# Preparing the normalised attention: chunks unrolled, the next chunk's bias adds inside the stack, squares on ScalarE

## The edit

All three engines run the four chunks as unrolled code. TensorE's projection of chunk c + 2 follows the stack transposes of chunk c and waits for the gate and for the bias adds (`qkv_taken`) of the chunk before it; normalised rows go three chunks ahead, and the empty fifth chunk is gone. The biased queries and keys alternate between two buffers (`qk_of`). VectorE adds the biases of chunk c + 1 between the query half and the key half of chunk c's stack. The squares move to ScalarE (`cos_square`), and its square root for chunk c + 1 stands after the second of the four takes of chunk c.

```diff
--- before.py
+++ after.py
@@ -867,20 +867,27 @@
 
 
             pe.wait_ge(wb_in, WB_IN)
-            def project(c):
+            def cos_project(c):
                 transposed(2, c)
+                if c > 0:
+                    pe.wait_ge(gate_taken, c)
                 pe.matmul(ps[7][0:HID, :], b_wg1[:, :], xnT[:, :], start=True, stop=True).then_inc(gate_psum, 1)
+                if c > 0:
+                    pe.wait_ge(qkv_taken, NC + c)
                 project_qkv(b_wqkv)
 
             front(2, 0)
-            project(0)
+            cos_project(0)
             front(2, 1)
-            with pe.Fori(0, NC - 1) as c:
-                project(c + 1)
+            cos_project(1)
+            front(2, 2)
+            for c in range(NC):
                 transpose_cos(0, c)
-                front(2, c + 2)
-            transpose_cos(0, NC - 1)
-            front_left(2)
+                if c + 2 < NC:
+                    cos_project(c + 2)
+                if c + 3 < NC:
+                    front(2, c + 3)
+            pe.sem_inc(xT_psum, 1)
             pe.wait_ge(gmean_ready, 1)
             pe.matmul(ps[7][:, 0:1], b_wg2[:, :], gmean[:, :], start=True, stop=True).then_inc(glogit_psum, 1)
             pe.wait_ge(os_clear, 1)
@@ -1244,8 +1251,8 @@
 
             proto_layer(1, 0)
 
-            def take_cos(n, c):
-                for g in range(HG):
+            def take_cos(n, c, groups=range(HG)):
+                for g in groups:
                     act.wait_ge(stackT_psum, c * HG + (NC * HG * n + g + 1 + HG))
                     act.activation(KQ[:, g, :, bass.ds(c * CT, CT)],
                                    ps[5 + g % 2].bitcast(F16).rearrange("p (a t) -> p a t", a=2), ACT.Copy).then_inc(kq_ready, 1)
@@ -1266,16 +1273,30 @@
                 act.activation(cz[0:HID, 0, :], ps[7][0:HID, :], ACT.Gelu, bias=b_bg1[:, 0:1],
                                accum_out=gsum[:, bass.ds(c, 1)]).then_inc(gate_taken, 1)
 
+            def cos_square(c):
+                act.wait_ge(qk_biased, NC + c + 1)
+                act.activation(qk_sq, qk_of[c % 2], ACT.Square).then_inc(qk_squared, 1)
+
             front(2, 0)
             gates(0)
             front(2, 1)
+            cos_square(0)
             root(NC)
-            with act.Fori(0, NC - 1) as c:
-                gates(c + 1)
-                take_cos(0, c)
-                front(2, c + 2)
-                root(c + (NC + 1))
-            take_cos(0, NC - 1)
+            gates(1)
+            front(2, 2)
+            for c in range(NC):
+                more = c + 1 < NC
+                if more:
+                    cos_square(c + 1)
+                take_cos(0, c, range(0, HG // 2))
+                if more:
+                    root(NC + c + 1)
+                take_cos(0, c, range(HG // 2, HG))
+                if c + 2 < NC:
+                    gates(c + 2)
+                if c + 3 < NC:
+                    front(2, c + 3)
+            act.sem_inc(xT_ready, 1)
             act.wait_ge(glogit_psum, 1)
             act.wait_ge(gneg_ready, 1)
             act.activation(gexp[:, 0:1], ps[7][:, 0:1], ACT.Exp, scale=-1.0, bias=gneg[:, 0:1])
@@ -1458,25 +1479,6 @@
             steps.done(dve.tensor_scalar(lanef[:, :], lanef[:, :], 3.0, None, ALU.is_le))
             steps.done(dve.tensor_tensor(weigh[:, ROUNDS - 1:ROUNDS], weigh[:, ROUNDS - 1:ROUNDS], lanef[:, :], ALU.mult))
             dve.wait_ge(wa_in, WA_IN)
-
-            def take_qkv(n, c, bias, v):
-
-                dve.wait_ge(qkv_psum, c + (NC * n + 1))
-                for j in range(2):
-                    steps.mark(dve.tensor_tensor(b4(qk[:, j, :]), b4(ps[2 + j]), rep(bias[:, j * D:(j + 1) * D], TPC), ALU.add))
-                steps.mark(dve.tensor_tensor(v[:, :, :, 0:DH], ps[4].rearrange("p (t h d) -> p t h d", t=TPC, h=H),
-                                             rep(bias[:, 2 * D:3 * D], TPC).rearrange("p t (h d) -> p t h d", h=H), ALU.add))
-                steps.wait()
-
-            def head_norms(n, c, op, guard):
-
-                steps.done(dve.tensor_tensor(qk_sq, qk, qk, ALU.mult))
-                dve.tensor_reduce(n2[:, :], qk_sq.rearrange("p a (g d) -> p (a g) d", d=DH), AX, ALU.add).then_inc(qk_norm2, 1)
-                dve.wait_ge(qk_norm, c + (NC * n + 1))
-                steps.done(dve.tensor_scalar(nrm[:, :], nrm[:, :], guard, None, op))
-                steps.done(dve.reciprocal(nrm[:, :], nrm[:, :]))
-                return dve.tensor_tensor(qk.rearrange("p a (g d) -> p (a g) d", d=DH), qk.rearrange("p a (g d) -> p (a g) d", d=DH),
-                                         col(nrm[:, :], DH), ALU.mult)
 
             def stack_cos(n, c, q, k, scale):
 
@@ -1711,24 +1713,66 @@
             for m in (cos_q, cos_k):
                 steps.done(dve.memset(m[:, :, 3 * DH:32], 0.0))
             dve.tensor_scalar(gneg[:, :], b_gcol[:, 1:2], -1.0, None, ALU.mult).then_inc(gneg_ready, 1)
-            def normed(c):
-                take_qkv(1, c, b_bqkv, vaug[:, bass.ds(c * TPC, TPC), :, :])
-                front(2, c + 1)
-                steps.done(head_norms(1, c, ALU.max, 1e-12))
-
-            def stacked(c):
-                stack_cos(0, c, qk[:, 0, :], qk[:, 1, :], S_COS)
+            def cos_take(c):
+                heads = qk_of[c % 2]
+                dve.wait_ge(qkv_psum, NC + c + 1)
+                steps.mark(dve.tensor_tensor(b4(heads[:, 0, :]), b4(ps[2]), rep(b_bqkv[:, 0:D], TPC), ALU.add))
+                dve.tensor_tensor(b4(heads[:, 1, :]), b4(ps[3]), rep(b_bqkv[:, D:2 * D], TPC), ALU.add).then_inc(qk_biased, 1)
+                dve.tensor_tensor(vaug[:, c * TPC:(c + 1) * TPC, :, 0:DH], ps[4].rearrange("p (t h d) -> p t h d", t=TPC, h=H),
+                                  rep(b_bqkv[:, 2 * D:3 * D], TPC).rearrange("p t (h d) -> p t h d", h=H), ALU.add).then_inc(qkv_taken, 1)
+
+            def cos_sums(c):
+                steps.wait()
+                dve.wait_ge(qk_squared, NC + c + 1)
+                dve.tensor_reduce(n2[:, :], qk_sq.rearrange("p a (g d) -> p (a g) d", d=DH), AX, ALU.add).then_inc(qk_norm2, 1)
+
+            def cos_inverse(c):
+                dve.wait_ge(qk_norm, NC + c + 1)
+                steps.done(dve.tensor_scalar(nrm[:, :], nrm[:, :], 1e-12, None, ALU.max))
+                steps.done(dve.reciprocal(nrm[:, :], nrm[:, :]))
+
+            def cos_scaled(c):
+                heads = qk_of[c % 2].rearrange("p a (g d) -> p (a g) d", d=DH)
+                dve.wait_ge(qk_biased, NC + c + 1)
+                steps.done(dve.tensor_tensor(heads, heads, col(nrm[:, :], DH), ALU.mult))
+
+            def cos_stack(c, a):
+                if a == 0:
+                    dve.wait_ge(stackT_psum, HG * c + HG)
+                halves = (cos_q, cos_k)[a].rearrange("p g (r d) -> p g r d", d=DH)
+                high = halves[:, :, 0:2, :] if a == 0 else halves[:, :, 0:3:2, :]
+                src = qk_of[c % 2][:, a, :].rearrange("p (g d) -> p g d", d=DH)
+                steps.done(dve.tensor_scalar(high, src.unsqueeze(2).broadcast_to([P, TPC * H, 2, DH]), S_COS, None, ALU.mult))
+                ins = dve.scalar_tensor_tensor(halves[:, :, 2 - a, :], src, S_COS, halves[:, :, 0, :], ALU.mult, ALU.subtract)
+                if a == 0:
+                    steps.mark(ins)
+                else:
+                    ins.then_inc(stack_ready, 1)
+                    dve.wait_ge(stack_ready, c + 1)
+
+            front(2, 0)
+            cos_take(0)
+            front(2, 1)
+            cos_sums(0)
+            cos_inverse(0)
+            front(2, 2)
+            cos_scaled(0)
+            for c in range(NC):
+                more = c + 1 < NC
+                cos_stack(c, 0)
+                if more:
+                    cos_take(c + 1)
+                cos_stack(c, 1)
                 dve.tensor_copy(scrap[:, :], nrm[:, 0:1]).then_inc(v_ready, 1)
-
-            front(2, 0)
-            normed(0)
-            with dve.Fori(0, NC - 1) as c:
-                steps.enter(c, 10)
-                stacked(c)
-                normed(c + 1)
-            steps.leave(NC - 1)
-            stacked(NC - 1)
-            front_left(2)
+                if more:
+                    cos_sums(c + 1)
+                if c + 3 < NC:
+                    front(2, c + 3)
+                if more:
+                    cos_inverse(c + 1)
+                    cos_scaled(c + 1)
+            dve.wait_ge(qkv_taken, 2 * NC)
+            dve.sem_inc(xn_ready, 1)
 
             dve.wait_ge(gate_taken, NC)
             steps.done(dve.tensor_reduce(gmean[:, :], gsum[:, :], AX, ALU.add))
```

## The computation

```
x = layernorm(x)
Q, K, V = heads(x @ Wq.T + bq), heads(x @ Wk.T + bk), heads(x @ Wv.T + bv)
Qn = Q / max(norm(Q), 1e-12);  Kn = K / max(norm(K), 1e-12)
attn = softmax(Qn @ Kn.T / sqrt(8))
h = gelu(x @ Wg1.T + bg1);  gate = sigmoid(mean(h @ Wg2.T + bg2))
out = (attn @ V * sigmoid(g) * gate) @ Wo.T + bo
```

## The kernel as it stood

| | |
|---|---|
| median of 3 runs | 2142.67 us (2141.48 to 2142.83) |
| profiled execution | 2141.66 us |
| its span | 2139.6 us |
| busy in the span: TensorE, VectorE, ScalarE | 1751.2, 1310.7, 1372.6 us |
| the part that the diff touches, from the first normalised rows to the last takes | 204.7 to 271.0 us |
| busy in that part: TensorE, VectorE, ScalarE | 37.19, 43.56, 32.78 us |
| share of full TensorE clock granted in that part | 0.76 |

### Its profile

The page is one execution under the profiler, slowest core; times in us unless marked ns, Lnnn a source line. Parts: engine busy times, 40 slices in busy tenths (PEclk is TensorE's granted clock), DMA queues, the critical chain, the costliest instruction groups (busy, mean ns, idle before and its releaser), DMA issues.

```text
span 2139.6 us, 32662 instructions
## 1 busy us (share of the span) xinstructions
PE 1751.2 (82%) x12810; PEld 739.9 (35%) x12810; DVE 1310.7 (61%) x2352; ACT 1372.6 (64%) x1842; POOL 33.7 (2%) x82
## 2 busy tenths in 40 slices
PE   5867588888888785694696769999999999997388
PEld 4546311111111264563464522222222222222356
DVE  5585700000000274576897888999898999982687
ACT  1113599999999842313474717777777777776266
POOL 2000000000000000010000000000000000000000
PEclk9979899999999987796798979999999999999589
DMA  1000000000000000001000000000000000000100
GB/s 52 1 15 0 0 1 1 1 1 1 1 1 1 1 5 1 1 2 40 1 0 6 2 0 1 1 1 1 1 1 1 1 1 1 1 1 7 33 1 20
DMA packets 10525, 11.11 MB, mean 5 GB/s; under 512 B 1984, under 2 KB 8480, under 8 KB 10400
## 3 DMA queue, kind: packets, MB, share of 16 engines
q1 hardware_dynamic: 10400, 9.36, 1.5%
HBM read 8.25 MB, written 1.05 MB: 4 GB/s over the span
## 4 chain that ended last, share of the span: by engine, by line
PE 52%; ACT 19%; DVE 17%; issue 11%; DMA 0%; DVEq 0%; ACTq 0%; SPq 0%
ACT BIG L1259 14%; PE banks L1116 12%; PE banks L1138 11%; PE banks L1126 6%; PE banks L1012 3%; PE banks L996 2%; DVE W4K L2056 2%; DVE BIG L1848 2%; PE banks L656 2%; PE banks L846 2%; ACT probs L1375 1%; PE banks L607 1%; PE banks L931 1%; PE banks L935 1%; PE banks L821 1%
## 5 line engine op out<-in xcount | busy, mean ns | idle before, releaser
L1375 ACT ACTIVATE probs<-banks 128x512 f32<-128x512 f32 x1024 | 529.5, 604 | 185.2 <-PE banks L1116 183.8
L2034 DVE TENSOR_REDUCE W4K<-banks 128x2 f32<-128x1024 f32 x472 | 556.2, 1220 | 64.6 <-PE banks L1126 64.6
L1259 ACT ACTIVATE BIG<-banks 128x1536 f32<-128x1536 f32 x342 | 459.4, 1592 | 2.6 <-PE banks L684 2.5
L1116 PE MATMUL banks<-BIG 128*128 128x512 f16 x1024 | 308.7, 385 | 3.6 <-DVE W4K L2056 2.5
L696 PE MATMUL banks<-BIG 128*32 128x512 f32 x2048 | 275.8, 611 | 6.0 <-DVE W4K L1689 5.6
L1138 PE MATMUL banks<-probs,W4K 128*32 128x512 f32 x2048 | 273.0, 605 | 0.8 <-ACT probs L1375 0.6
L684 PE MATMUL banks<-BIG 32*128 32x512 f16 x1024 | 134.3, 387 | 61.8 <-ACT BIG L1259 61.6
L1116 PEld LDWEIGHTS banks<-BIG 128*128 128x128 f16 x1024 | 81.4, 97 | 289.3 <-ACT probs L1375 249.6
L1689 DVE COPY W4K<-banks 128x512 f32<-128x512 f32 x16 | 11.1, 691 | 268.0 <-PE banks L696 268.0
L1126 PE MATMUL banks<-BIG 64*128 64x512 f16 x944 | 146.8, 385 | 0.6
L1328 ACT ACTIVATE W4K<-banks 128x1024 f32<-128x1024 f32 x64 | 65.4, 1021 | 100.2 <-PE banks L996 93.3
(11 more groups left out here) (338 smaller groups left out, 1979.4 us busy)
## 6 DMA issues: line engine op xcount, KB each, us to landing
BIG<-in_m_w SPq DMA_DIRECT2D x2, 1024.0 KB, 5.5
BIG<-W4K SPq DMA_DIRECT2D x64, 1.0 KB
out<-X SPq DMA_DIRECT2D x1, 1024.0 KB, 5.1
a_proj<-in_a_proj SPq DMA_DIRECT2D x16, 1.0 KB
BIG<-in_f_B SPq DMA_DIRECT2D x1, 256.0 KB, 2.8
BIG<-in_f_A SPq DMA_DIRECT2D x1, 256.0 KB, 3.0
a_proj<-in_r_wr SPq DMA_DIRECT2D x1, 256.0 KB, 2.8
W4K<-in_r_br SPq DMA_DIRECT2D x1, 256.0 KB, 3.0
```

The source lines that it names most:

```text
L1116: pe.matmul(ps[score_bank(m)], RK[:, head, kt * P:(kt + 1) * P], RQ[:, head, i % NC * CT:(i % NC + 1) * CT], start=True, stop=True).then_i ...
L1259: act.activation(cprobs[:, m % CRING:m % CRING + w, :], banks[:, m % (2 * CW):m % (2 * CW) + w, :], ACT.Exp, scale=1.0 / (S_COS * S_COS * ...
L1375: act.activation(probs[:, kt % 2, j, :], ps[score_bank(m)], ACT.Exp, scale=1.0 / (S_ROT * S_ROT * (DH + RD) ** 0.5)).then_inc(rexp_done, 1)
L2034: dve.tensor_reduce(mxp[:, b % 2, col0:col0 + TPC * NC + 1:TPC * NC], banks[:, bank:bank + 2, :], AX, ALU.max).then_inc(ring_taken, 1)
```

## Forecast, written ahead of the run

One chain per chunk, with no engine full, was taken to bound the preparation. Terms +4.0 (first stack), +2.4 (two periods) and -3.3 (last period) gave about +3 us: 2145.5 us, between 2141.5 and 2149.0 in 8 cases of 10.

## On the chip

| | before | after |
|---|---|---|
| median, 13 runs each | 2141.83 us | 2148.98 us |
| range of the runs | 2137.85 to 2144.80 | 2144.09 to 2156.23 |
| span of the profiled execution | 2139.6 us | 2147.2 us |
| preparation: first normalised rows to first exponential | 67.93 us | 72.32 us |

A forecast was written before the change was run, and what follows sets the result against it.

The forecast's parts named there:

- likeliest within 0.2%: Whole kernel: time within 0.2% of the kernel before, given chance 0.70; faster by over 0.2% was given 0.08.
- No engine is full, one chain per chunk bounds this part, and the projection enters it: Preparation ahead of the attention: one chain per chunk bounds it; the stack now waits for the next chunk's projection.
- the period of 13.1 us: Before the change, third chunk's first stack transposes (252.84) to the next chunk's (265.94), read with the projection off the path.
- The projection starts about 6.3 us after the stack: Two periods with a projection: it starts only after the previous chunk's fourth take, about 6.3 us after the stack.
- The periods cost about 1.2 us each: Two periods containing the projection: 15.6 us, about 14 at the higher clock, against 13.3 to 14.2; together +2.4 us.
- The first stack comes about 4 us later: Ahead of the first stack: squares queue behind a copy, one more normalisation (1.1) and bias adds (1.94); +4.0 us.
- The last period, without a projection, gains 3.3: Last period between stacks: having no projection, it shrinks to about 9.8 us, a term of -3.3 us.
- The root between the takes adds about 1.6 us ahead of the projection: ScalarE, between the takes: table load (1.28) and root (about 0.3) now come before the projection can start.
- If the projections come earlier: Other side, for the periods: they fall to VectorE's own work, about 11.9 us, time about 2139.5 us; no separate chance.
- over 0.2%: Whole kernel: slower than the kernel before by over 0.2%, given chance 0.22.

## Afterwards

### Why the prediction was right in kind and short in size

The main cause of the slower kernel: the change put the next chunk's projection on the chain that bounds the preparation, the first part of the attention, whose length is divided into periods from one chunk's stack transposes to the next's. The bias adds of chunk c + 1 now stand between the two halves of chunk c's stack, so the stack can't be finished before the projection is, and TensorE starts that projection, with its gate matmul, only after ScalarE's fourth take of chunk c - 1, 6.1 to 6.5 us after that chunk's stack transposes start. VectorE then waited 3.50 and 4.93 us for it, where before it waited for no projection but the first. The decisive number: with TensorE's wait for the fourth take moved behind the projection, and nothing else touched, the preparation fell from 72.7 to 64.3 us and the kernel from 2146.96 to 2139.89 us, below the 2141.95 of the kernel before. Part of that is the earlier start (2.5 and 2.1 us in the two periods) and part the clock at which the projection then ran (1.5 and 2.1 us); why the clock rose was not tested by itself.

Point by point, against a forecast of about 3 us slower, likeliest within 0.2%:

- *No engine is full, one chain per chunk bounds this part, and the projection enters it.* Right, though the period of 13.1 us from which the forecast read that the projection runs beside the chain holds none; the two that hold one bear it out, ending it 3.4 and 1.4 us ahead of the next stack. VectorE had less to do (37.5 us busy in the preparation against 43.5 before) and still finished later.
- *The projection starts about 6.3 us after the stack.* It started 6.28 and 6.10 us after it.
- *The periods cost about 1.2 us each.* This is the term that was mis-sized. They were put at 15.6 us at the low clock or about 14 at the high one, between the two in the sum; they measured 15.12 and 16.38, costing 1.8 and 2.2. The step that was short is the projection itself: it had been read at 2.94 and 3.99 us, the last two chunks of the trace before, though the first two there took 4.10 and 4.31; on the chain it took 4.45 and 5.08, with granted clock shares of 0.64 and 0.56. With the wait moved, so that the gate matmul follows the stack transposes at once, both projections ran at 1.00 and took 2.94. In the changed kernel TensorE sat idle for 2.4 us ahead of the gate matmul; but with the root put back behind the fourth take it sat idle for only 1.1 us, and the projections still took 5.05 and 4.18. So the length of that gap alone does not explain the clock, which was not varied by itself.
- *The first stack comes about 4 us later, by the queue ahead of it and the bias adds in it.* It came 3.45 us later. With the squares put ahead of the row copy on ScalarE and one normalisation moved into the wait for the root, 1.9 us of that went away; moving the bias adds out of the stack took away 1.9 as well.
- *The last period, without a projection, gains 3.3.* It gained 3.04 us.
- *The root between the takes adds about 1.6 us ahead of the projection.* With the root put back behind the fourth take the gate matmul started 1.5 and 0.9 us earlier after the stack, and the four takes spanned 4.1 us instead of 5.38, so the root cost 1.3. The Trainium skill, "ScalarE: Activation LUTs", section "What ACT_TABLE_LOAD costs", puts a table switch at about 2.66 us with a drain of about 1.38 us in it. Here the load and the gap around it, from the end of the second take at 232.53 to the root at 233.84, took 1.31 us, and the measurement decides.
- *If the projections come earlier, the periods fall to VectorE's own work, about 11.9 us, and the time to about 2139.5.* Not the case of this change, but close in price: with the wait moved the periods were 11.6 and 12.2 us and the kernel took 2139.89. The reason given was not right, so the closeness is in part luck: VectorE was busy for 9.3 and 8.3 us of those periods and waited 2.1 and 3.5 us for ScalarE's root.

The terms as measured sum to +4.4 us instead of +3. The runs were 6.9 us apart in the first comparison (4.5 to 9.2) and 4.9 when both kernels were run again (2.4 to 7.5). Both estimates are over 0.2% (4.3 us), which had been given 0.22, though the second interval reaches below it; the case held likeliest, within 0.2% at 0.70, did not come by either estimate. The first median, 2148.98 us, lay just inside the range, which ended at 2149.0; the second was 2146.96. What the first comparison has over 4.4 lies in parts whose instructions the change doesn't touch. Their length varied by 7 us between traces, and the changed kernel's two traces were the longest there; whether some of it is a consequence of the change stays open.

### What to carry to other kernels

Work that one engine moves ahead is only ahead if its input is: before putting a consumer inside a chain, find the wait that its producer starts behind. Here the producer stood behind a wait that guards the reuse of two PSUM banks by the next transposes, not by the projection; moving that wait to where the banks are reused was worth 7.1 us in the median, against the 4.9 to 6.9 that the whole change cost. And a duration of TensorE read from the profile belongs to the order and the granted clock it was read at: the same projection took 2.94 us in one order and up to 5.08 in another, and all its instances in a trace, not the nearest two, bound the term.

### What the runs showed of the hardware that was not expected

The same 24 matmuls of the projection took between 2.94 and 5.08 us in these traces, by the granted clock alone: 2.94 us at a share of 1.00, 3.99 at 0.72, 4.45 at 0.64, 5.08 at 0.56. The changed kernel, which has them on its chain, also scattered more: its 13 runs lay within 12.1 us (2144.09 to 2156.23), the 13 of the kernel before within 7.0, and the 11 with the wait moved within 3.8 (2138.28 to 2142.06). Whether the projection's clock is what spreads the runs is not shown: the two projections on the chain differ by 2.1 us each between the extremes seen, 4.3 together, and with the root put back behind the fourth take, where they are on the chain as well, the 10 runs lay within 6.0 us.
